# The first norm of batch 0 in two halves, with K apart from V, in a one-core adaLN block

## The chip, the cores and the metric

One core of one Trainium2 chip runs the whole kernel. The metric is the device time of one execution in microseconds (us); three runs are shown for the kernel before, with their median. One more execution was taken with the hardware profiler, and every row below comes from that one.

## The reference

A transformer block with adaptive layer norm. x is [2, 512, 256] (two batches b, 512 tokens, 256 channels), c is [2, 256]; everything is float32.

```
mod = (silu(c) @ wmod).reshape(2, 6, 1, 256)
sa, ca, ga, sb, cb, gb = mod[:, 0] ... mod[:, 5]        # ga, gb: kept at least 0.25 away from 0
h = layernorm(x) * (1 + ca) + sa
q, k = elu(h Wq^T) + 1, elu(h Wk^T) + 1;  v = h Wv^T    # 16 heads of 16
kv = k^T v per head;  z = 1 / (q . sum(k) + 1e-6)
x = x + ga * ((q kv z) Wo^T)
h = layernorm(x) * (1 + cb) + sb
x = x + gb * down(silu(gate(h)) * up(h))                # 704 hidden units, int weights with scales
```

## The kernel before

The kernel is written engine by engine, with semaphores set by hand: TensorE (PE) multiplies and turns tiles, VectorE (DVE), ScalarE (ACT) and GpSimd (POOL) do the elementwise work, SyncE (SP) issues the loads and stores. Each engine runs its list of work in the order in which it is written, and a wait holds up all that stands behind it on that engine. The tokens of a batch are four tiles of 128 (NT = 4), the channels two chunks of 128 (KC = 2); batch 0 is tiles 0 to 3 and batch 1 tiles 4 to 7.

Products have nearly float32 accuracy: an operand is split into a part rounded to float32r (`_hi`) and the remainder (`_lo`), and a product is hi·hi + lo·hi + hi·lo. So each operand has to be turned by PE into PSUM, rounded by ACT into `_hi` (`hi_of`, L471), and subtracted by DVE into `_lo` (`lo_of`, L651).

The eight PSUM banks are handed out in a fixed circular order (`psum_order`, L55); PE waits for the last reader of a bank's earlier content (`wait_free`).

The start of the kernel, in its order on each engine:

- SP (L349): x of batch 0 in two halves, Wk, Wv, then the columns of wmod for the first norm in two pieces (`load_wm(0, ...)`), Wq, x of batch 1, the rest of wmod, Wo, and the FFN's weights. ACT's own queue loads c as columns, in two non-contiguous loads (L461).
- PE (L1067): 12 warm-up products (L1069), the turning of Wk and Wv by chunk (L1075), the product of silu(c) with wmod (`modulation`, L889), the turning of the normed x of batch 0, four tiles at once (`h_transposed(0, 0)`, L912), the turning of the modulation (L896), the turning of Wq, and then K and V together for batch 0 (`kv_project_first`): hi·hi for all four tiles (L935), then the two low products (L941). Behind them come `h_transposed(0, 1)` for batch 1, q of batch 0, the modulation's second part, and K and V of batch 1.
- DVE (L797): statistics of batch 0's four tiles, xn (L627) for all four, the low parts of Wk and Wv (L657), the modulation's copy (L668, L669), then chunk 1 of h (`h_split`, L630: h rounded, h whole, remainder L648), and only then the statistics of batch 1 (L606).
- ACT: silu(c) (L464), the high parts of Wk and Wv, chunk 0 of h (`h_out`, L508), the high part of Wq; then exp and x + 1 for the feature map of K and the copy of V (`kv_out`), half of batch 1's xn (L505), and so on.
- POOL: rstd by a power (L400), chunk 0's remainder (`h_low`, L415), and the FFN weights' conversion (L407).

The rest of the kernel (attention, output projection, second norm, FFN) is not changed but for the names of its semaphores' counts.

## Time and profile before

| what | value |
|---|---|
| runs of the kernel before | 92.89, 93.14, 93.19 us, median 93.14 us |
| the profiled execution: time, and span of the core | 92.76 us, 90.8 us |
| busy: PE, weight loads, DVE, ACT, POOL | 80.6, 69.9, 70.3, 47.9, 36.2 us |

The span runs from the first to the last instruction of the profile; the execution's time holds some 2 us more around it. Engines are written as above; PEld is PE's loading of the stationary operand, SPq and ACTq are the issuing of DMAs. L12 is line 12 of the kernel. In a row of the timeline the first number is the start, the second the length from the first to the end of the last of the merged instructions, and the bracket says how long the engine was idle before and what released it. The clock (PEclk) is the share of TensorE's 2.4 GHz that was granted.

### The profile page before, as it was taken

What the parts mean: (1) busy time and instruction counts of PE and PEld (TensorE: products, weight loads), DVE (VectorE), ACT (ScalarE), POOL (GpSimd) and SP (SyncE); (2) the same over time, 40 slices, a digit from 0 to 9 for tenths busy, and PEclk for the clock granted to TensorE, in tenths of its full rate; (3) what the DMA queues carried; (4) which work ended last, traced back from release to release, by engine and by line L of the source; (5) the groups of instructions that cost most, each with busy time, mean ns of one, the idle gap of its engine ahead of it and who ended that gap; (6) DMA issues with size and microseconds to landing.
All of it is one profiled execution on the core that took longest, in us unless ns stands there. A gap on an engine that the chain in (4) does not pass through costs nothing.

```text
span 90.8 us, 1579 instructions
## 1 busy us (share of the span) xinstructions
PE 80.6 (89%) x545; PEld 69.9 (77%) x545; DVE 70.3 (77%) x167; ACT 47.9 (53%) x96; POOL 36.2 (40%) x47
## 2 busy tenths in 40 slices
PE   5947698999789999989999994999999999999960
PEld 5935566586478989969989893888888899899950
DVE  2357899969795375979999499499999999748680
ACT  1304493895867888993249994565633232320000
POOL 6021050928999000000004050456928168994300
PEclk9999999999999999999999999999999999999997
DMA  1899999990000000000000000000000000013142
GB/s 27 222 343 372 410 367 307 316 247 0 0 0 4 4 0 0 0 0 7 0 0 0 0 7 7 0 7 0 0 4 0 0 0 0 0 61 112 46 165 85
DMA packets 7945, 7.08 MB, mean 78 GB/s; under 512 B 2944, under 2 KB 6912, under 8 KB 7936
## 3 DMA queue, kind: packets, MB, share of 16 engines
q1 hardware_dynamic: 7392, 6.96, 24.4%
q8 instruction: 6, 0.10, 0.4%
q10 hardware_dynamic: 544, 0.00, 0.3%
q14 instruction: 3, 0.02, 0.1%
HBM read 5.91 MB, written 1.05 MB: 77 GB/s over the span
## 4 chain that ended last, share of the span: by engine, by line
PE 65%; DVE 13%; DMA 6%; ACT 5%; issue 5%; SPq 2%; POOL 1%; ACTq 0%
PE bank L871 25%; PE bank L1024 22%; PE bank L1062 6%; DMA wm<-in_L_wmod 6%; PE bank L881 4%; PE bank L912 3%; DVE act_lo L648 2%; ACT exp_ring L487 2%; DVE k_tok L696 2%; DVE stats L606 1%; PE bank L889 1%; DVE xn L727 1%; ACT inc_ring L488 1%; POOL rstd L400 1%; SPq L338 1%
## 5 line engine op out<-in xcount | busy, mean ns | idle before, releaser
L422 POOL TENSOR_TENSOR work<-inc_ring,work 128x512 fp32r<-128x512 f32 x10 | 13.0, 1300 | 8.0 <-DVE work L783 8.0
L537 ACT ACTIVATE exp_ring<-bank,sgT 128x512 f32<-128x512 f32 (+1 forms) x12 | 8.2, 685 | 14.9 <-PE bank L1024 10.8
L400 POOL TENSOR_TENSOR rstd<-var_eps,neg_half 128x4 f32<-128x4 f32 x4 | 4.1, 1016 | 27.2 <-DVE var_eps L615 27.2
L1024 PE MATMUL bank<-act_hi,ffn_hi 128*128 128x512 f32 x44 | 13.5, 396 | 1.3 <-issue 1.3
L1024 PE MATMUL bank<-act_lo,ffn_hi 128*128 128x512 f32 x44 | 13.3, 391 | 0.0
L779 DVE SCALAR_TENSOR_TENSOR inc_ring<-bank,suT,exp_ring 128x512 f32<-128x512 f32 (+1 forms) x12 | 9.0, 747 | 2.0 <-ACT exp_ring L537 1.3
L871 PE MATMUL bank<-work,act_hi 128*128 128x256 f32 (+1 forms) x48 | 10.4, 325 | 0.1
L1024 PEld LDWEIGHTS bank<-act_hi,ffn_hi 128*128 128x128 f32 x44 | 7.9, 188 | 2.9 <-issue 1.5
L415 POOL TENSOR_TENSOR act_lo<-h_full,act_hi 128x512 fp32r<-128x512 f32 x4 | 6.0, 1488 | 10.4 <-ACT h_full L517 10.4
L1024 PEld LDWEIGHTS bank<-act_lo,ffn_hi 128*128 128x128 f32 x44 | 8.3, 188 | 1.8
L783 DVE CAST work<-inc_ring 128x512 fp32r<-128x512 f32 (+1 forms) x12 | 8.2, 681 | 0.4
L487 ACT ACTIVATE exp_ring<-bank 128x256 f32<-128x256 f32 (+1 forms) x12 | 5.4, 453 | 5.3 <-PE bank L871 2.3
L871 PEld LDWEIGHTS bank<-work,act_hi 128*128 128x128 f32 x48 | 7.3, 190 | 1.1 <-issue 0.3
L606 DVE BATCH_NORM_STATS2 stats<-x_tok 128x6 f32<-128x256 f32 x16 | 5.9, 416 | 2.8 <-DMA x_tok<-in_L_attn_x 2.7
L407 POOL TENSOR_SCALAR work<-w_int 128x512 fp32r<-128x512 int32 x9 | 6.6, 749 | 0.7 <-DMA w_int<-in_L_ffn_wq_up 0.7
L696 DVE SCALAR_TENSOR_TENSOR k_tok<-exp_ring,inc_ring 128x256 f32<-128x256 f32 x8 | 5.0, 639 | 1.8 <-ACT inc_ring L488 1.7
L871 PEld LDWEIGHTS bank<-ffn_hi,work 128*128 128x128 f32 x44 | 5.8, 189 | 0.3
L871 PE MATMUL bank<-ffn_hi,work 128*128 128x256 f32 x44 | 5.9, 283 | 0.0
L477 ACT ACTIVATE ffn_hi<-bank 128x512 fp32r<-128x512 f32 x9 | 4.9, 615 | 1.6 <-PE bank L881 1.6
L871 PE MATMUL bank<-work,act_lo 128*128 128x256 f32 (+1 forms) x24 | 5.7, 318 | 0.0
L488 ACT ACTIVATE inc_ring<-bank 128x256 f32<-128x256 f32 (+1 forms) x12 | 5.4, 453 | 0.0
L1062 PE MATMUL bank<-ffn_hi,work 128*128 128x256 f32 x44 | 5.4, 283 | 0.0
(97 smaller groups left out, 169.7 us busy)
## 6 DMA issues: line engine op xcount, KB each, us to landing
x_tok<-in_L_attn_x SPq DMA_DIRECT2D x4, 256.0 KB, 4.5
wm<-in_L_wmod SPq DMA_DIRECT2D x1, 1024.0 KB, 7.8
out<-qT SPq DMA_DIRECT2D x8, 128.0 KB, 1.8
w_int<-in_L_ffn_wq_down SPq DMA_DIRECT2D x1, 704.0 KB, 9.1
w_int<-in_L_ffn_wq_gate SPq DMA_DIRECT2D x1, 640.0 KB, 9.6
w_int<-in_L_ffn_wq_up SPq DMA_DIRECT2D x1, 640.0 KB, 10.3
wm<-in_L_wmod SPq DMA_DIRECT2D x2, 256.0 KB, 5.0
w_nat<-in_L_attn_Wk SPq DMA_DIRECT2D x1, 256.0 KB, 4.4
```

Source lines behind the costliest of these rows:

```text
L407: pool.tensor_scalar(nat_blocks(ffn_nat, j), nat_blocks(w_int, j), -float(ZERO_POINT), 1.0, ALU.add, ALU.mult).then_inc(ffn_nat_ready, 1)
L422: pool.tensor_tensor(gu_lo[b][:, m, :], gu_ring[:, i % RING, :], gu_hi[b][:, m, :].bitcast(F32), ALU.subtract).then_inc(gu_lo_ready, 1)
L487: act.activation(exp_ring[:, i % RING, 0:width], src, ACT.Exp).then_inc(exp_ready, 1)
L488: return act.activation(inc_ring[:, i % RING, 0:width], src, ACT.Copy, bias=1.0).then_inc(inc_ready, 1)
L537: last = act.activation(silu_ring[r, i % RING, :], ps("gate", b, m)[r, :], ACT.Silu, scale=sgT[r, m:m + 1])
L606: dve.bn_stats(stats[:, n, :], x_tok[:, n, :]).then_inc(bn_done, 1)
L696: dve.scalar_tensor_tensor(to, exp_ring[:, i % RING, 0:width], 1.0, inc_ring[:, i % RING, 0:width], ALU.min, ALU.max).then_inc(phi_ready, 1)
L779: last = dve.scalar_tensor_tensor(gu_ring[r, i % RING, :], up, suT[r, m:m + 1], silu_ring[r, i % RING, :], ALU.mult, ALU.mult)
L783: dve.tensor_copy(gu_hi[b][r, m, :], gu_ring[r, i % RING, :]).then_inc(gu_hi_ready, 1)
L871: last = pe.matmul(dst, lhsT, rhs, start=i == 0, stop=i == len(pairs) - 1)
L1024: last = pe.matmul(ps(name, b, m)[:, :], up_weight(weight, names.index(name), k, m), act[:, k, tok], start=step is steps[0], stop=step is ...
L1062: last = pe.matmul(ps("down", 1, t)[:, 0:C], lhsT, rhs, start=m == 0 and i == 0, stop=m == MC - 1 and i == len(pairs) - 1)
```

## The change

- The five norms become units (`NORM_UNITS`): batch 0's first norm is two units of two token tiles (units 0 and 1), batch 1's first norm is unit 2, the second norms are units 3 and 4. DVE takes the statistics of both halves first, each with its own variance and rstd, then xn of unit 0. xn of unit 1 is made by POOL.
- K and V have banks and high and low parts of their own: Wk is turned whole, then Wv, and the products of tiles 0 and 1 go in pieces of K and V (`kv_project_halves`) as operands become ready. Tiles 2 and 3, and those of batch 1, follow whole, the h-low products last (`kv_project_late`).
- SP loads the first norm's columns of wmod in one piece, ahead of Wk and Wv.
- c is loaded as four rows of 128; ACT takes silu of the rows, PE turns them, and DVE copies the result into `cs_wide`. That copy is now the first thing that DVE does after its constants.
- The warm-up is 4 products, then the turning of c, then 3 more. An Exp on one column comes behind the silu, so that its table is loaded there.
- On DVE the low parts of Wk and Wv come behind the first half of h; h's chunk 1 is rounded from the whole h in SBUF by a copy, no longer from PSUM.

```diff
-WARM_UP = 12
+WARM_UP = 4, 3
 H_LOW_AT = 2
+NORM_UNITS = (0, 0, 2), (0, 2, 4), (0, 4, 8), (1, 0, 4), (1, 4, 8)
...
-    order = [("warm", 0)]
-    order += [("wkvT", k) for k in range(KC)] + [("mod", 0)]
-    order += [("hT", 0, 0, k) for k in range(KC)] + [("wqT", 0)]
-    order += [("kv", t) for t in range(NT)]
-    order += [("hT", 0, 1, k) for k in range(KC)]
+    order = [("warm", 0), ("cT", 0), ("mod", 0), ("wkT", 0)]
+    order += [("hT", 0, k) for k in range(KC)] + [("wvT", 0)]
+    order += [("kv", t) for t in range(2)]
+    order += [("hT", 1, k) for k in range(KC)] + [("wqT", 0)]
+    order += [("kv", t) for t in range(2, NT)]
+    order += [("hT", 2, k) for k in range(KC)]
...
+        def xn_maker(u, n):
+
+            first, end = NORM_UNITS[u][1:]
+            if u < 2:
+                return 2 * u
+            return int(n >= (first + end) // 2)
...
-            load_x(0)
+            for half in range(2):
+                load_x(0, half)
+            load_wm(0, SA, GA)
             load_w(1, Wk)
             load_w(2, Wv)
-            load_wm(0, SA, CA)
-            load_wm(0, CA, GA)
             load_w(0, Wq)
-            load_x(1)
+            for half in range(2):
+                load_x(1, half)
...
             pool.wait_ge(const_ready, 1)
-            rstd_of(0, 0)
-            h_low(0, 0)
-            rstd_of(0, 1)
+            rstd_of(0)
+            rstd_of(1)
+            pool.wait_ge(neg_mean_ready, 1)
+            for n in range(*NORM_UNITS[1][1:]):
+                pool.tensor_scalar(xn[:, n, :], x_tok[:, n, :], rstd[:, n:n + 1], neg_mean[:, n:n + 1],
+                                   ALU.mult, ALU.add).then_inc(xn_ready[2], 1)
+            h_low(0)
+            h_low(1)
+            rstd_of(2)
             pool.wait_ge(pads_ready, 1)
             for j in range(NPIECE):
                 weight_hi(j)
                 if j == H_LOW_AT:
-                    h_low(0, 1)
+                    h_low(2)
...
-            for b in range(B):
-                act.dma_start(cT[:, b, :], c[b].rearrange("(k p) -> p k", p=P), allow_slow_non_contiguous=True).then_inc(c_in, 16)
-            act.wait_ge(c_in, 16 * B)
-            act.wait_ge(cs_zeroed, 1)
-            act.activation(cs_wide[:, :, 0:B], cT[:].rearrange("p b k -> p k b"), ACT.Silu).then_inc(cs_ready, 1)
+            act.dma_start(c_rows[:], c.rearrange("b (k p) -> (b k) p", p=P)).then_inc(c_in, 16)
+            act.wait_ge(c_in, 16)
+            act.activation(cs_rows[:], c_rows[:], ACT.Silu).then_inc(cs_rows_ready, 1)
+            act.wait_ge(const_ready, 1)
+            act.activation(table_probe[:], neg_half[:, 0:1], ACT.Exp).then_inc(table_probed, 1)
...
+            def h_high(u, k):
+
+                norm, first, end = NORM_UNITS[u]
                 scale, shift = ((CA, SA), (CB, SB))[norm]
+                b = first // NT
                 act.wait_ge(mod_copied, 2 * (norm + 1))
-                wait_filled(act, "hT", norm, b, 0)
-                act.activation(act_hi[:, 0, b * T:(b + 1) * T], ps("hT", norm, b, 0)[:, :], ACT.Identity,
-                               bias=modT[:, shift, b:b + 1], scale=modT[:, scale, b:b + 1]).then_inc(h_hi_ready[0], 1)
-                if norm or b:
-                    act.wait_ge(h_lo_ready[0], norm * B + b)
-                act.activation(h_full[:, 0, :], ps("hT", norm, b, 0)[:, :], ACT.Identity, bias=modT[:, shift, b:b + 1],
-                               scale=modT[:, scale, b:b + 1]).then_inc(h_full_ready[0], 1)
+                wait_filled(act, "hT", u, k)
+                act.activation(act_hi[:, k, unit_columns(u)[0]], ps("hT", u, k)[:, 0:(end - first) * P], ACT.Identity,
+                               bias=modT[:, shift + k, b:b + 1], scale=modT[:, scale + k, b:b + 1]).then_inc(h_hi_ready[k], 1)
+
+            def h_whole(u):
+
+                norm, first, end = NORM_UNITS[u]
+                scale, shift = ((CA, SA), (CB, SB))[norm]
+                b = first // NT
+                if u > 1:
+                    act.wait_ge(h_lo_ready[0], u)
+                act.activation(h_full[:, 0, unit_columns(u)[1]], ps("hT", u, 0)[:, 0:(end - first) * P], ACT.Identity,
+                               bias=modT[:, shift, b:b + 1], scale=modT[:, scale, b:b + 1]).then_inc(h_full_ready[0], 1)
...
-            for k in range(KC):
-                hi_of(w_hi_ready, wkv_hi[:, k, :], "wkvT", k)
             mod_rows_out(0)
-            h_out(0, 0)
+            hi_of(w_hi_ready, wkv_hi[:, :, 0:C], "wkT", 0)
+            h_high(0, 0)
+            h_whole(0)
+            hi_of(w_hi_ready, wkv_hi[:, :, C:2 * C], "wvT", 0)
+            h_high(1, 0)
+            h_whole(1)
             hi_of(w_hi_ready, wq_hi, "wqT", 0)
             for t in range(2):
                 kv_out(t)
-            normalise(0, 1)
+            normalise(2)
             kv_out(2)
-            h_out(0, 1)
+            h_high(2, 0)
+            h_whole(2)
             kv_out(3)
...
+            def normalise(u):
+
+                some = slice(*NORM_UNITS[u][1:])
+                dve.wait_ge(rstd_ready, u + 1)
+                if u:
                     dve.scalar_tensor_tensor(neg_mean[:, some], mean_var[:, some, 0], -1.0, rstd[:, some],
                                              ALU.mult, ALU.mult).then_inc(neg_mean_ready, 1)
-                for n in range(b * NT, b * NT + (NT if first else NT // 2)):
-                    dve.tensor_scalar(xn[:, n, :], x_tok[:, n, :], mean_var[:, n, 0:1], rstd[:, n:n + 1],
-                                      ALU.subtract, ALU.mult).then_inc(xn_ready[0], 1)
-
-            def h_split(norm, b):
-
+                for n in range(*NORM_UNITS[u][1:]):
+                    if xn_maker(u, n) == 0:
+                        dve.tensor_scalar(xn[:, n, :], x_tok[:, n, :], mean_var[:, n, 0:1], rstd[:, n:n + 1],
+                                          ALU.subtract, ALU.mult).then_inc(xn_ready[0], 1)
+
+            def h_split(u):
+
+                norm, first, end = NORM_UNITS[u]
                 scale, shift = ((CA, SA), (CB, SB))[norm]
-                i = norm * B + b
+                b = first // NT
+                tok, own = unit_columns(u)
                 dve.wait_ge(mod_copied, 2 * (norm + 1))
-                wait_filled(dve, "hT", norm, b, 1)
-                if i:
-                    dve.wait_ge(h_lo_ready[1], i)
-                high = act_hi[:, 1, b * T:(b + 1) * T]
-                if i == 0:
-                    dve.tensor_scalar(high, ps("hT", norm, b, 1)[:, :], modT[:, scale + 1, b:b + 1],
-                                      modT[:, shift + 1, b:b + 1], ALU.mult, ALU.add).then_inc(h_hi_ready[1], 1)
-                dve.tensor_scalar(h_full[:, 1, :], ps("hT", norm, b, 1)[:, :], modT[:, scale + 1, b:b + 1],
+                wait_filled(dve, "hT", u, 1)
+                if u > 1:
+                    dve.wait_ge(h_lo_ready[1], u)
+                dve.tensor_scalar(h_full[:, 1, own], ps("hT", u, 1)[:, 0:(end - first) * P], modT[:, scale + 1, b:b + 1],
                                   modT[:, shift + 1, b:b + 1], ALU.mult, ALU.add).then_inc(h_full_ready[1], 1)
-                dve.wait_ge(h_full_ready[1], i + 1)
-                if i:
-                    dve.tensor_copy(high, h_full[:, 1, :]).then_inc(h_hi_ready[1], 1)
-                dve.wait_ge(h_hi_ready[1], i + 1)
-                dve.tensor_tensor(act_lo[:, 1, b * T:(b + 1) * T], h_full[:, 1, :],
-                                  act_hi[:, 1, b * T:(b + 1) * T].bitcast(F32), ALU.subtract).then_inc(h_lo_ready[1], 1)
+                dve.wait_ge(h_full_ready[1], u + 1)
+                dve.tensor_copy(act_hi[:, 1, tok], h_full[:, 1, own]).then_inc(h_hi_ready[1], 1)
+                dve.wait_ge(h_hi_ready[1], u + 1)
+                dve.tensor_tensor(act_lo[:, 1, tok], h_full[:, 1, own],
+                                  act_hi[:, 1, tok].bitcast(F32), ALU.subtract).then_inc(h_lo_ready[1], 1)
...
+            wait_filled(dve, "cT", 0)
+            dve.wait_ge(cs_zeroed, 1)
+            dve.tensor_copy(cs_wide[:, :, 0:B], ps("cT", 0)[:, 0:B * KC].rearrange("p (b k) -> p k b", b=B)
+                            ).then_inc(cs_ready, 1)
             for half in range(2):
                 sums(0, 0, half)
-            statistics(0, 0)
-            normalise(0, 0)
-            for k in range(KC):
-                lo_of(w_hi_ready, k + 1, w_lo_ready, wkv_lo[:, k, :], wkv_hi[:, k, :], "wkvT", k)
+                statistics(half)
+            normalise(0)
+            normalise(1)
             modulation_copied(0)
-            h_split(0, 0)
+            h_split(0)
+            lo_of(w_hi_ready, 1, w_lo_ready, wkv_lo[:, :, 0:C], wkv_hi[:, :, 0:C], "wkT", 0)
+            lo_of(w_hi_ready, 2, w_lo_ready, wkv_lo[:, :, C:2 * C], wkv_hi[:, :, C:2 * C], "wvT", 0)
+            h_split(1)
             for half in range(2):
                 sums(0, 1, half)
-            statistics(0, 1)
+            statistics(2)
             lo_of(w_hi_ready, KC + 1, w_lo_ready, wq_lo, wq_hi, "wqT", 0)
             phi(k_tok[:, 0, :], C)
-            normalise(0, 1)
+            normalise(2)
             phi(k_tok[:, 1, :], C)
-            h_split(0, 1)
+            h_split(2)
...
+            def kv_project_halves(tiles):
+
+
+                for t in tiles:
                     wait_free(pe, "kv", t)
-                    for i, (lhsT, rhs) in enumerate(kv_pairs(t)[:KC]):
-                        pe.matmul(ps("kv", t)[:, :], lhsT, rhs, start=i == 0, stop=False)
-                pe.wait_ge(w_lo_ready, KC)
-                h_split(0)
-                for t in range(NT):
-                    others = kv_pairs(t)[KC:]
-                    for i, (lhsT, rhs) in enumerate(others):
-                        last = pe.matmul(ps("kv", t)[:, :], lhsT, rhs, start=False, stop=i == len(others) - 1)
-                    fills(last, "kv", t)
+
+                def part(t, cols, k, act, weight, start=False, stop=False):
+                    return pe.matmul(ps("kv", t)[:, cols], act[:, k, t * P:(t + 1) * P], weight[:, k, cols],
+                                     start=start, stop=stop, skip_group_check=True)
+
+                keys, values = slice(0, C), slice(C, 2 * C)
+                for k in range(KC):
+                    pe.wait_ge(h_hi_ready[k], 1)
+                pe.wait_ge(w_hi_ready, 1)
+                for t in tiles:
+                    for k in range(KC):
+                        part(t, keys, k, act_hi, wkv_hi, start=k == 0)
+                h_transposed(1)
+                pe.wait_ge(w_hi_ready, 2)
+                for t in tiles:
+                    for k in range(KC):
+                        part(t, values, k, act_hi, wkv_hi)
+                h_low_there(0, (1,))
+                for t in tiles:
+                    part(t, slice(0, 2 * C), 1, act_lo, wkv_hi)
+                pe.wait_ge(w_lo_ready, 1)
+                for t in tiles:
+                    for k in range(KC):
+                        part(t, keys, k, act_hi, wkv_lo)
+                h_low_there(0, (0,))
+                for t in tiles:
+                    part(t, slice(0, 2 * C), 0, act_lo, wkv_hi)
+                pe.wait_ge(w_lo_ready, 2)
+                for t in tiles:
+                    part(t, values, 0, act_hi, wkv_lo)
+                    fills(part(t, values, 1, act_hi, wkv_lo, stop=True), "kv", t)
+
+            def kv_project_late(n, u):
+
+                wait_free(pe, "kv", n)
+                tok = slice(n * P, (n + 1) * P)
+                for k in range(KC):
+                    pe.wait_ge(h_hi_ready[k], u + 1)
+                    pe.matmul(ps("kv", n)[:, :], act_hi[:, k, tok], wkv_hi[:, k, :], start=k == 0, stop=False)
+                for k in range(KC):
+                    pe.matmul(ps("kv", n)[:, :], act_hi[:, k, tok], wkv_lo[:, k, :], start=False, stop=False)
+                for k in reversed(range(KC)):
+                    h_low_there(u, (k,))
+                    last = pe.matmul(ps("kv", n)[:, :], act_lo[:, k, tok], wkv_hi[:, k, :], start=False, stop=k == 0)
+                fills(last, "kv", n)
...
-            for _ in range(WARM_UP):
+            for _ in range(WARM_UP[0]):
+                pe.matmul(ps("warm", 0)[:, 0:P], ones[:], ones[:], start=True, stop=True)
+            pe.wait_ge(const_step, 4)
+            pe.wait_ge(cs_rows_ready, 1)
+            fills(pe.transpose(ps("cT", 0)[:, 0:B * KC], cs_rows[:], ident[0:B * KC, 0:B * KC]), "cT", 0)
+            for _ in range(WARM_UP[1]):
                 last = pe.matmul(ps("warm", 0)[:, 0:P], ones[:], ones[:], start=True, stop=True)
             fills(last, "warm", 0)
-            pe.wait_ge(const_ready, 4)
+            pe.wait_ge(cs_ready, 1)
+            pe.wait_ge(wm_in[0], 16)
+            modulation(0, range(SA, GA))
             pe.wait_ge(w_in[1], 16)
+            fills(transposed(("wkT", 0), [w_nat[:, 1, o, k * P:(k + 1) * P] for k in range(KC) for o in range(KC)]), "wkT", 0)
+            modulation_turned(0)
+            h_transposed(0)
             pe.wait_ge(w_in[2], 16)
-            for k in range(KC):
-                fills(transposed(("wkvT", k), [w_nat[:, w, o, k * P:(k + 1) * P] for w in (1, 2) for o in range(KC)]), "wkvT", k)
-            pe.wait_ge(cs_ready, 1)
-            pe.wait_ge(wm_in[0], 2 * 16)
-            modulation(0, range(SA, GA))
-            h_transposed(0, 0)
-            modulation_turned(0)
+            fills(transposed(("wvT", 0), [w_nat[:, 2, o, k * P:(k + 1) * P] for k in range(KC) for o in range(KC)]), "wvT", 0)
+            kv_project_halves(range(2))
             pe.wait_ge(w_in[0], 16)
             fills(transposed(("wqT", 0), [w_nat[:, 0, o, k * P:(k + 1) * P] for k in range(KC) for o in range(KC)]), "wqT", 0)
-            pe.wait_ge(w_hi_ready, KC)
-            for ready in h_hi_ready:
-                pe.wait_ge(ready, 1)
-            kv_project_first()
-            h_transposed(0, 1)
+            for t in range(2, NT):
+                kv_project_late(t, 1)
+            h_transposed(2)
             pe.wait_ge(w_lo_ready, KC + 1)
             for o in range(KC):
                 q_project(0, o)
             pe.wait_ge(wm_in[1], 16)
             modulation(1, [*range(GA, SB), *range(GB, GB + KC)])
-            h_split(1)
             for t in range(NT):
-                kv_project(NT + t)
+                kv_project_late(NT + t, 2)
                 if t == 0:
                     modulation_turned(1)
```

## Rows read from the trace of the kernel before

**Rows 1.** The chain of work that ended last, whole span: start us, us, what.

```profile
3.19 5.12 DMA wm<-in_L_wmod
...
10.53 0.81 DVE act_hi L640
...
12.09 1.80 DVE act_lo L648
...
13.89 1.31 DVE stats L606 x4
...
15.77 1.02 POOL rstd L400
...
25.60 5.99 PE bank L871 x34
...
82.41 5.29 PE bank L1062 x44
```

**Rows 2.** Timeline, PE, 6 to 20 us: start us, us, engine line op, [idle before <-releaser].

```profile
6.95 1.07 PE L881 MATMUL bank<-ident,w_nat 128*128 128x128 f32 x8 [1.43 <-DMA w_nat<-in_L_attn_Wv]
...
8.45 0.64 PE L889 MATMUL bank<-wm,cs_wide 128*32 128x128 f32 x16 [0.44 <-DMA wm<-in_L_wmod]
...
9.02 1.09 PE L912 MATMUL bank<-ident,xn 128*128 128x128 f32 x8
...
9.95 0.27 PE L896 MATMUL bank<-ident,mod_rows 128*128 128x128 f32 x1
...
17.38 0.63 PE L941 MATMUL bank<-work,act_hi 128*128 128x512 f32 x2
...
18.26 1.10 PE L912 MATMUL bank<-ident,xn 128*128 128x128 f32 x8 [0.25 <-DVE xn L627]
```

**Rows 3.** Timeline, SP's queue: the issues of Wv and of wm's two pieces.

```profile
2.16 0.47 SPq L338 DMA_DIRECT2D w_nat<-in_L_attn_Wv  x1
...
2.68 0.98 SPq L347 DMA_DIRECT2D wm<-in_L_wmod  x2
```

**Rows 4.** Issues to landing, us: Wv (median); wm's three loads (by tile).

```profile
w_nat<-in_L_attn_Wv SPq DMA_DIRECT2D x1, 256.0 KB, 4.6
...
DMA to landing us min/median/max: 4.9/5.1/7.8
```

**Rows 5.** One line by shape, DVE's L696: duration ns min/median/max, starts, forms.

```profile
L696 DVE SCALAR_TENSOR_TENSOR k_tok<-exp_ring,inc_ring x8: 414/454/1512, 16.2 to 30.6; 128x256 f32<-128x256 f32 x8
L696 DVE SCALAR_TENSOR_TENSOR qT<-exp_ring,inc_ring x4: 681/877/1092, 24.2 to 37.5; 128x512 f32<-128x512 f32 x4
```

**Rows 6.** Timeline, DVE, POOL and ACT around batch 0's split and batch 1's.

```profile
5.37 0.21 ACT L464 ACTIVATE cs_wide<-cT 128x4 f32<-128x4 f32 x1 [2.23 <-DMA cT<-in_L_c]
...
8.59 1.28 DVE L657 TENSOR_TENSOR work<-bank,work 128x512 fp32r<-128x512 f32 x2
...
12.05 1.30 POOL L415 TENSOR_TENSOR act_lo<-h_full,act_hi 128x512 fp32r<-128x512 f32 x1 [4.80 <-ACT h_full L517]
...
12.48 1.28 ACT L487 ACT_TABLE_LOAD   x1
...
15.25 0.38 ACT L487 ACTIVATE exp_ring<-bank 128x256 f32<-128x256 f32 x1 [1.49 <-PE bank L941]
...
18.68 0.62 POOL L407 TENSOR_SCALAR work<-w_int 128x512 fp32r<-128x512 int32 x1 [0.71 <-DMA w_int<-in_L_ffn_wq_up]
...
20.30 0.43 DVE L646 CAST act_hi<-h_full 128x512 fp32r<-128x512 f32 x1
...
20.77 0.69 DVE L648 TENSOR_TENSOR act_lo<-h_full,act_hi 128x512 fp32r<-128x512 f32 x1
```

**Rows 7.** Windows, end: us, PE, PEld, DVE, ACT, POOL busy (x), PEclk, DMA share, GB/s.

```profile
87.00:88.00 1.00, 0.69 (x6) 0.48 (x5) 0.70 (x2) 0.00 (x0) 0.00 (x0) 1.00 0.51 170
...
89.00:90.00 1.00, 0.00 (x0) 0.00 (x0) 0.00 (x0) 0.00 (x0) 0.00 (x0) 0.78 0.39 131
```

**Rows 8.** Weight loads of the warm-up matmuls, line L1069: duration ns min/median/max.

```profile
L1069 PEld LDWEIGHTS bank<-ones x24: 192/333/333, 1.1 to 5.1; 128*128 128x128 f32 x24
```

More of the change, by code:

```diff
@@ L76, in psum_order @@
     order += [("ffnT", j) for j in FFN_FILL[2]]
-    order += [("pass", 1)] + [("hT", 1, 0, k) for k in range(KC)] + [("wo", 1, p) for p in range(NT // 2)]
+    order += [("pass", 1)] + [("hT", 3, k) for k in range(KC)] + [("wo", 1, p) for p in range(NT // 2)]
     for b in range(B):
@@ L81, in psum_order @@
             if (b, m) == (0, H1_AT):
-                order += [("hT", 1, 1, k) for k in range(KC)]
+                order += [("hT", 4, k) for k in range(KC)]
             if b == 1 and m >= MC - NT:
@@ L307, in last_read, with unit_columns, xn_made @@
                     "count": lambda _: (count_ready, 1)}[kind](*i)
+        def unit_columns(u):
+            first, end = NORM_UNITS[u][1:]
+            at = first % NT
+            return slice(first * P, end * P), slice(at * P, (at + end - first) * P)
+        def xn_maker(u, n):
+            first, end = NORM_UNITS[u][1:]
+            if u < 2:
+                return 2 * u
+            return int(n >= (first + end) // 2)
+        def xn_made(u, n):
+            by = xn_maker(u, n)
+            return sum(1 for v in range(u + 1) for i in range(*NORM_UNITS[v][1:])
+                       if xn_maker(v, i) == by and (v < u or i <= n))
         def on_vector(b, t):
@@ L338, in load_w, with load_x @@
                 sp.dma_start(w_nat[:, i, :, :], w.rearrange("(k p) c -> p k c", p=P)).then_inc(w_in[i], 16)
[L340 to L343 removed]
+            def load_x(b, half):
+                t = slice(half * NT // 2, (half + 1) * NT // 2)
+                sp.dma_start(x_tok[:, b * NT:(b + 1) * NT, :][:, t, :], x_dram[b][:, t, :]).then_inc(x_in[b][half], 16)
             def load_wm(i, first, end):
@@ L578, in _ @@
             ffn_out(FFN_FILL[2][0])
-            h_out(1, 0)
+            h_high(3, 0)
+            h_whole(3)
             for j in FFN_FILL[2][1:]:
@@ L606, in sums, with statistics @@
                     dve.bn_stats(stats[:, n, :], x_tok[:, n, :]).then_inc(bn_done, 1)
-            def statistics(norm, b):
-                i = norm * B + b
-                for t in range(NT):
-                    n = b * NT + t
-                    dve.wait_ge(bn_done, i * NT + t + 1)
+            def statistics(u):
+                first, end = NORM_UNITS[u][1:]
+                before = sum(v[2] - v[1] for v in NORM_UNITS[:u])
+                for n in range(first, end):
+                    dve.wait_ge(bn_done, before + n - first + 1)
@@ L845, in _ @@
                 sums(1, 1, half)
-            statistics(1, 1)
+            statistics(4)
             dve.wait_ge(count_ready, 1)
```

118 lines of the change are left out of this document (54 added, 64 removed).

## Prediction

> **What bounds the kernel now.** I read the chain of waits first: from 25.6 us on it is nearly all PE [rows 1], and nothing there is changed, so the change is worth what it takes off the start. There the chain runs from the landing of wm through DVE: h of batch 0 from 10.53, its remainder, and then batch 1's statistics from 13.89, whose rstd and xn release PE [rows 1]. The timeline of PE shows the same from its side: K and V of batch 0 end at 17.38 + 0.63 = 18.01, and the turning of batch 1 starts at 18.26 after a wait of 0.25 for DVE's xn [rows 2]. So PE and DVE reach that point almost together. A change that shortens PE alone gains nothing there; what it gains must come from DVE's list ahead of batch 1's statistics.
>
> **The loads.** A load lands by what lies ahead of it: Wv, in fourth place, at 2.16 + 4.6 = 6.8, wm's first piece, in fifth, at 2.68 + 4.9 = 7.6, and its second, in sixth, at 3.19 + 5.12 = 8.31 [rows 1, 3, 4]. With wm in third and fourth place I put it at 6.8, Wk at 7.6 and Wv at 8.3. wm is then 1.5 earlier. One issue less brings every later issue on SP forward by half of 0.98 [rows 3], which I cost at nothing, because the loads behind are limited by their queue.
>
> **From wm to h.** The modulation started 0.14 after the landing and takes 0.64 [rows 1, 2]: 6.95 to 7.6. Wk's four turnings, now between it and the modulation's own turning, start at 7.75, one per (1.07 - 0.27)/7 = 0.115 [rows 2]. The modulation's turning follows at 8.2, and four turnings of x, 3 x 0.115 + 0.27 = 0.62, end at 8.93. From the turning of the modulation to the first operation on h it took 10.53 - 9.95 = 0.58 [rows 1, 2], so it is ready at 8.8, and h can start at 8.95: 1.58 earlier.
>
> **DVE from h to batch 1's statistics.** Before: 13.89 - 10.53 = 3.36. Now for each half: h whole, the copy, the remainder. DVE's L696 took 0.414 at 256 columns and 0.681 at 512 [rows 5], so I take 0.27 off the 512-wide rows: h whole 0.81 - 0.27 = 0.54, the remainder 0.69 - 0.27 = 0.42; the copy lies between 0.22 and 0.43, and I take 0.29 [rows 1, 6]. A half is 1.25, two are 2.5. The low parts of Wk and Wv, 1.28 together at 8.59 [rows 6], lay under the wait for the modulation; that cover is gone, so they count in full. 3.8 in all puts the statistics at 12.75.
>
> To this comes what POOL does to DVE. At 12.09 DVE's remainder took 1.80 beside POOL's, which had started 0.04 sooner and took 1.30; at 20.77 the same operation took 0.69 [rows 1, 6]. So a meeting cost 1.1 at full width, about 0.6 at half. Two can happen. In the first half DVE's remainder starts near 9.85, while ACT needs two passes for chunk 0 (0.5 each; a 256-wide pass without scale took 0.38 [rows 6]), so that POOL starts near 10.0: DVE is first, 0. In the second half K's four half-width products start at 9.9 and the turning of x ends at 10.95; ACT's two passes release POOL near 12.0, and DVE's copy is due at 8.95 + 1.25 + 1.28 + 0.54 = 12.0 too. I take one meeting: statistics at 13.35. The bounds are 12.75 and, with two, 13.95. The Trainium skill (SBUF — State Buffer, Who interferes with whom) says that a DVE operation with two SBUF inputs, or a wide copy, is shut out while a GpSimd operation that reads SBUF holds their shared port; the pair 1.80 and 0.69 agrees, and by it both meetings are possible and the sum is 13.35 to 13.95.
>
> **The sum.** 13.35 - 13.89 is -0.54. The steps from there to batch 1's turning (rstd at 1.02, xn, ACT's two tiles) are unchanged, so that turning starts at 17.7. PE is there sooner: a 512-wide product takes 0.23 (two in 0.46, the row's 0.63 less the tail), 24 of them 5.5, with eight turnings 0.9: 9.9 + 6.4 = 16.3. The 1.7 us that PE gains becomes a wait of 1.4. Behind the turning all engines follow it, and one thing does not: POOL's third weight piece waits for a DMA until 18.68 and ends at 19.3 [rows 6], and batch 1's remainder comes behind it. That is due at 20.8 less the gain, so gains up to 1.5 pass. The profiled execution's 92.76 becomes 92.2; the median of the runs is 0.4 above that execution, so 92.6.
>
> **Edits that I cost at nothing.** POOL now makes two rstds and two tiles of xn: 2 x 1.02, which is the price at four columns and the upper end [rows 1], and at most 2 x 0.62, the price of a 512-wide pass [rows 6]. PE needs the second half at 10.4. If c lands as late as now, at 5.37 [rows 6], DVE's statistics start at 6.05 and take 0.95 a half (0.65, and half of 15.77 - 13.89 - 1.31 = 0.57 for the variances [rows 1]); POOL then ends near 10.4, so that even this end costs nothing. Without the cover, the two tiles would cost up to 1.2. The table load of 1.28, which lay in ACT's wait that ended at 15.25 [rows 6], goes behind the silu: at that late end too it ends by 6.9, ahead of ACT's first work at 7.6. The wait for the turned c now stands ahead of all of DVE's statistics. At the late end the first half's statistics, rstd and two xn (0.95 + 1.02 + 0.82, xn at the 256-wide 0.41 [rows 5]) end at 8.85, where x is turned from 8.3: from 0 to +0.5, and I take 0, since c comes in one load of rows and not in two of columns. Batch 1's K and V begin with the high parts and no longer wait for POOL first, but PE waits there for ACT anyway.
>
> **The rivals.**
> *No collision* (the DVE list at its shortest): 12.75, that is -1.1, time 92.0. For it: the two engines are due within 0.1 of each other, and either may be first. It takes DVE winning twice in a row.
> *Nothing left*: two meetings, or c late, or wm not sooner because the larger load takes as long as its two pieces: +0.1 to -0.2, time 93.1. For it: the low parts and the second half stand on the one engine that bounds this stage.
> *The clock falls* (the other side). Twelve warm-up products become four, a wait for c, and three: PE ends near 4.6 and is idle until 6.95, 2.3 us; before, the gap was 1.43 [rows 2], and no turning behind it ran slowly. At the end of the span PE's last product ended at 82.41 + 5.29 = 87.70 and the mean granted clock of 89 to 90 is 0.78 [rows 1, 7], so that it fell from 2.4 to 1.2 GHz near 89.6, 1.9 us after PE's last work. The warm-up's own weight loads took 0.333 early and 0.192 late [rows 8]: 1.73 times. The steps of PE ahead of h (0.64 + 0.46 + 0.12 + 0.62 = 1.84) would take up to 1.34 longer, and h, with DVE's whole list, would come later by that: -0.54 + 1.34 = +0.8, time 93.9; with two thirds of it +0.4, time 93.5. It decides when over 0.74 of those 1.84 us run at the lower level. Against it: the busy work until 4.6 may carry the clock past 7. The Trainium skill (TensorE: Matmul & The Clock Gate, Why this matters for your kernels) warns that idle gaps between bursts of products return the array to half its rate; by that rule the time is this rival's, and rows 7 show such a fall, though after the last product only.
>
> **How the numbers follow.** A measurement of this kernel can tell 0.3%, 0.28 us, from no change. The forecast (one meeting, -0.3 to -0.9) gets 0.38, no collision 0.15, nothing left 0.21, the clock 0.26. The first two are faster: 0.53; slower is the clock's: 0.26; the rest is 0.21. The likeliest case alone is 92.2 to 92.9. The range reaches down to 91.8, which takes in most of the second case, and up to 93.8, most of the fourth; about 0.1 is left out above and less than that below.
>
> **What would show it.** Right: wm's product starts near 7.0; DVE's first operation on h near 9.0, batch 1's statistics near 13.4, with one of DVE's 256-wide copies or remainders 0.6 longer than its twin; PE waits over 1 us for xn ahead of batch 1's turning, and from there on each row is about 0.5 sooner. Wrong: PEclk below 1.00 between 5 and 12, or turnings of Wk apart by 0.2; statistics of batch 1 at 13.9 or later; or a wait behind 18 us that swallows the gain, on POOL's weight pieces above all.

## The result, and the profile after

The change made the kernel slower: 94.83 us (94.30 to 95.66, four runs) against 93.16 (92.89 to 93.35), a ratio of 1.017 with a 95% interval of 1.013 to 1.022. A ratio in this text compares the undisturbed executions of two kernels, a median takes all of them. The profiled execution took 94.56 us with a span of 92.7, 1.8 and 1.9 more than the one of before.

The timeline of PE in the kernel after, which answers to [rows 2]:

```profile
3.30 1.65 PE L1156 MATMUL bank<-ones 128*128 128x128 f32 x6
7.33 1.08 PE L941 MATMUL bank<-wm,cs_wide 128*32 128x128 f32 x16 [2.38 <-DMA wm<-in_L_wmod]
8.34 1.12 PE L933 MATMUL bank<-ident,w_nat 128*128 128x128 f32 x4
9.25 0.42 PE L948 MATMUL bank<-ident,mod_rows 128*128 128x128 f32 x1
9.46 1.06 PE L958 MATMUL bank<-ident,xn 128*128 128x128 f32 x4
...
11.77 1.19 PE L982 MATMUL bank<-work,act_hi 128*128 128x256 f32 x4 [0.39 <-DVE act_hi L692]
...
19.33 1.10 PE L958 MATMUL bank<-ident,xn 128*128 128x128 f32 x8 [0.29 <-DVE xn L676]
```

PE was idle from 4.95 to 7.33, and then everything was slow: the modulation's product took 1.08 instead of 0.64, four turnings of Wk 1.12, four of x 1.06. Batch 1's turning came at 19.33, 1.07 later than in [rows 2]; the forecast was 17.7. The weight loads show the pace best. Two rows, of the warm-ups' second line and of the tile w_nat up to 14 us (ns, shortest/median/longest of one):

```profile
L1156 PEld LDWEIGHTS bank<-ones x6: 287/333/333, 3.3 to 4.3; 128*128 128x128 f32 x6
```
```profile
L933 PEld LDWEIGHTS bank<-ident,w_nat x8: 183/230/230, 8.3 to 10.7; 128*128 128x128 f32 x8
```

The six loads of the last three warm-ups have 287 to 333, as the slow ones in [rows 8], none the 192 of a fast one. Wk's and Wv's eight take 183 to 230. In the kernel before, the same tile's loads have a median of 141:

```profile
L881 PEld LDWEIGHTS bank<-ident,w_nat x12: 139/141/143, 6.9 to 10.3; 128*128 128x128 f32 x12
```

K's first products, at 11.77, still took 1.19, which were 0.71 in experiment 7. So TensorE was at the lower of its two levels, 1.2 GHz, through the whole of this stage. The granted clock doesn't tell it, neither in the page nor in the windows, whose columns are those of [rows 7]:

```profile
8.00:9.00 1.00, 1.00 (x11) 0.66 (x4) 0.00 (x0) 0.28 (x1) 0.03 (x1) 1.00 1.07 388
9.00:10.00 1.00, 1.00 (x7) 1.00 (x6) 0.23 (x2) 0.51 (x1) 0.00 (x0) 1.00 1.07 404
```

It reads 1.00 here all the same, so the pace has to be read from instructions of known size. The DMA issues (KB each, us to landing) answer to [rows 4]:

```profile
wm<-in_L_wmod SPq DMA_DIRECT2D x1, 512.0 KB, 5.5
w_nat<-in_L_attn_Wk SPq DMA_DIRECT2D x1, 256.0 KB, 5.8
```

wm was issued at 1.69 and landed at 7.19, where the forecast had 6.8; Wk, issued at 2.16, near 8.0, where it had 7.6. DVE and POOL, which answer to the second half of [rows 1]:

```profile
10.63 0.54 DVE L689 TENSOR_SCALAR h_full<-bank,modT 128x256 f32<-128x256 f32 x1 [0.69 <-PE bank L958]
...
11.54 0.98 DVE L694 TENSOR_TENSOR act_lo<-h_full,act_hi 128x256 fp32r<-128x256 f32 x1
12.45 1.28 DVE L703 TENSOR_TENSOR work<-bank,work 128x512 fp32r<-128x512 f32 x2
...
14.54 0.43 DVE L694 TENSOR_TENSOR act_lo<-h_full,act_hi 128x256 fp32r<-128x256 f32 x1
14.88 1.40 DVE L655 BATCH_NORM_STATS2 stats<-x_tok 128x6 f32<-128x256 f32 x4
```
```profile
11.52 0.73 POOL L442 TENSOR_TENSOR act_lo<-h_full,act_hi 128x256 fp32r<-128x256 f32 x1 [3.48 <-ACT h_full L560]
```

h starts at 10.63 (forecast 8.95). The remainder at 11.54 took 0.98 and its twin at 14.54 took 0.43: POOL's remainder had begun 0.02 sooner. The low parts between them took the 1.28 of the forecast. Batch 1's statistics start at 14.88, 1.0 later than in [rows 1]. The end of the chain has one thing more:

```profile
52.51 0.29 issue
52.79 3.06 PE bank L923 x24
55.86 1.76 issue
```

The same view of the kernel before:

```profile
51.45 0.11 issue
...
54.54 1.31 issue
55.85 5.75 PE bank L1024 x24
```

PE's wait ahead of its first FFN product, marked issue (no event in the trace releases it), is 1.76 where it was 1.31, and the one at 52.51 is 0.29 for 0.11. So 1.07 at batch 1's turning became 1.24 at 52.79, 1.77 at the first FFN product (57.62 against 55.85), and 1.84 at the last products (84.25 against 82.41 in [rows 1]).

### The profile page after: what moved, and what is told of

It reads as the page before. It is cut to its first block, busy times and chain, and to the rows that moved or that the text cites. A ratio compares the mean times of both kernels' runs of the same rounds, so it can differ in the third digit from the quotient of the medians.

```text
span 92.7 us, 1595 instructions
## 1 busy us (share of the span) xinstructions
PE 82.1 (89%) x544; PEld 71.6 (77%) x544; DVE 70.3 (76%) x171; ACT 48.7 (53%) x99; POOL 38.1 (41%) x51
## 4 chain that ended last, share of the span: by engine, by line
PE 70%; ACT 8%; DVE 7%; DMA 6%; issue 5%; SPq 1%; DVEq 0%; ACTq 0%
PE bank L1106 22%; PE bank L923 20%; PE bank L933 6%; DMA wm<-in_L_wmod 6%; PE bank L1144 6%; PE bank L982 4%; PE bank L958 3%; ACT exp_ring L520 2%; ACT inc_ring L521 2%; PE bank L941 2%; DVE k_tok L742 2%; PE bank L1018 2%; PE bank L1023 2%; PE bank L1020 2%; DVE xn L773 1%
## 5 line engine op out<-in xcount | busy, mean ns | idle before, releaser
L427 POOL TENSOR_TENSOR rstd<-var_eps,neg_half 128x4 f32<-128x4 f32 (+1 forms) x5 | 4.5, 909 | 25.0 <-DVE var_eps L664 25.0
L442 POOL TENSOR_TENSOR act_lo<-h_full,act_hi 128x512 fp32r<-128x512 f32 (+1 forms) x5 | 6.4, 1271 | 11.8 <-ACT h_full L560 11.8
L923 PEld LDWEIGHTS bank<-ffn_hi,work 128*128 128x128 f32 x44 | 5.8, 191 | 0.3
L923 PE MATMUL bank<-work,act_hi 128*128 128x256 f32 x32 | 5.5, 286 | 0.3 <-issue 0.3
L1144 PEld LDWEIGHTS bank<-ffn_hi,work 128*128 128x128 f32 x44 | 5.4, 192 | 0.0
L958 PE MATMUL bank<-ident,xn 128*128 128x128 f32 x32 | 5.0, 299 | 0.3 <-DVE xn L676 0.3
```

Source lines behind the costliest of these rows:

```text
L923: last = pe.matmul(dst, lhsT, rhs, start=i == 0, stop=i == len(pairs) - 1)
L958: last = pe.transpose(ps("hT", u, k)[:, at:at + P], xn[:, n, k * P:(k + 1) * P], ident[:])
L1144: last = pe.matmul(ps("down", 1, t)[:, 0:C], lhsT, rhs, start=m == 0 and i == 0, stop=m == MC - 1 and i == len(pairs) - 1)
```

## The experiments

**1. Longer warm-ups in the changed kernel.**

```
-WARM_UP = 4, 3
+WARM_UP = 6, 11
```

> The changed kernel with 6 and 11 warm-up products in place of 4 and 3, so that PE works until the wm load lands. Theory C (PE's clock stayed at the lower level until about 12.9 us): weight loads of Wk's turning at 0.14 and not 0.23, the modulation's product 0.64 and not 1.08, DVE's first operation on h near 9.4 and not 10.63, batch 1's statistics near 13.7 and not 14.88, time about 1.2 below the changed kernel, 93.4 (93.0 to 93.9). Rival D (the clock only hid behind DVE's longer list and the later loads): weight loads shorter, but time within 0.4 of the changed kernel's 94.8.

Measured: 93.31 us (91.94 to 94.65) against 93.39 on the same chip, ratio 0.989 (0.983 to 0.995); the changed kernel had 1.017. PE's timeline:

```profile
7.63 0.64 PE L941 MATMUL bank<-wm,cs_wide 128*32 128x128 f32 x16 [0.54 <-DMA wm<-in_L_wmod]
8.27 0.65 PE L933 MATMUL bank<-ident,w_nat 128*128 128x128 f32 x4
...
17.26 1.09 PE L958 MATMUL bank<-ident,xn 128*128 128x128 f32 x8
```

The product is back at 0.64, Wk's turnings are at 0.65, although wm landed later than in the changed kernel, at 7.49. h starts at 9.58, batch 1's statistics at 13.27, its turning 1.00 ahead of [rows 2]. That settles the start. Behind it PE's wait ahead of the first FFN product was 2.12 and the clock fell:

```profile
55.35 1.64 PE L1106 MATMUL bank<-act_hi,ffn_hi 128*128 128x512 f32 x4 [2.12 <-issue]
```
```profile
56.00:57.00 1.00, 1.00 (x4) 0.81 (x3) 0.33 (x2) 0.00 (x0) 0.53 (x1) 0.50 0.00 0
```

From that product to the last group of products it took 28.23 (55.35 to 83.58), in the changed kernel, whose clock did not fall there, 26.63 (57.62 to 84.25): 1.6 lost. So this one execution (93.80) is no faster, and the runs fall into two groups, 91.9 to 92.8 with a mean granted clock of 0.996 to 1.00, and 93.8 to 94.7 with 0.98.

**2. Shorter warm-ups in the kernel before**, nothing else.

```
-WARM_UP = 12
+WARM_UP = 7
```

> The kernel before with 7 warm-up products in place of 12, nothing else changed. Theory C: PE's weight loads stay at 0.23 or more in the first turnings, DVE's first operation on h comes about 0.7 to 1.3 later than 10.53, time 0.8 to 1.5 above the kernel before. Rival D: the time stays within 0.3 of the kernel before.

Measured: 95.06 us, ratio 1.019 (1.013 to 1.025). Its warm-up loads all took 288 to 338, but the loads of Wk's and Wv's turnings took 138 to 143 from 7.0 to 7.5. So the clock rose around the gap from 4.43 to 7.00, in which PE was idle. The windows show its fall behind that:

```profile
7.00:8.00 1.00, 1.00 (x8) 0.90 (x8) 0.68 (x3) 0.33 (x1) 0.29 (x1) 0.85 1.08 371
8.00:9.00 1.00, 0.83 (x14) 0.56 (x16) 1.00 (x4) 0.86 (x2) 0.00 (x0) 0.50 1.08 383
...
11.00:12.00 1.00, 0.89 (x8) 0.65 (x6) 0.47 (x3) 0.24 (x1) 0.00 (x0) 0.95 1.00 395
```

h starts at 11.76 (10.53 in [rows 1]) and batch 1's statistics at 15.04 (13.89). The warm-up alone, cut in the old kernel, costs about what the whole change cost, by a clock that falls instead of one that has not risen.

**3. No Exp behind the silu.**

```
-            act.activation(table_probe[:], neg_half[:, 0:1], ACT.Exp).then_inc(table_probed, 1)
```

> The changed kernel without the Exp on one column behind the silu (its table load goes back to ahead of the first feature map). Theory C: wm still lands near 7.2 and Wk near 8.3, time within 0.4 of the changed kernel. Rival T (the table load at 3.0 to 4.3 us holds up the loads, whose rate fell to 137 GB/s at 4 to 5 us): wm lands near 6.8 and Wk near 7.6, and the time falls by about 0.5.

Measured: 95.89 us (95.28 to 97.59), ratio 1.024 (1.018 to 1.031) to the kernel before. wm landed at 7.26 instead of 7.19, so the table's load doesn't delay the transfers. It came back where its wait was before, on ACT's path:

```profile
16.64 1.28 ACT L518 ACT_TABLE_LOAD   x1
```

The first k_tok that waits behind it moved from 17.52 to 18.70, and batch 1's turning from 19.33 to 20.55. The early table load is a good part of the change, and the forecast's nothing for it holds.

**4. wm behind Wk and Wv again**, in the changed kernel.

```
-            load_wm(0, SA, GA)
             load_w(1, Wk)
             load_w(2, Wv)
+            load_wm(0, SA, GA)
```

> The changed kernel with wm's first load back behind Wk and Wv (one piece still). If wm's landing releases the chain (as the sum had it): wm near 8.5, h later by 1.2, time 0.8 to 1.3 above the changed kernel. Rival W (Wk, whose turnings stand between the modulation and its own turning, bounds the stage as much): Wk lands near 6.9, h only 0.2 to 0.6 later, time within 0.5 of the changed kernel.

Measured: 96.75 us (95.90 to 98.08). wm was then there at 8.7, the modulation's product started 1.53 later, and batch 1's turning came at 21.31, 1.98 behind the changed kernel. wm's landing does release the chain, so its early place is worth more than 1 us.

**5 to 7. No branch** at the start of the FFN: in the kernel before, in the changed one, and in that with warm-ups of 6 and 11. All three leave out the second path, for wide weights, which these inputs don't take.

```
-            wide = pe.value_load(wide_count[0:1, 0:1])
-            with pe.If(wide > 0):
-                ffn(True)
-            with pe.Else():
-                ffn(False)
+            ffn(False)
```

> The kernel before without the branch at the start of the FFN, on PE and on DVE (it leaves out the second path, for wide weights, which these inputs do not take). Theory (PE's stall of 1.31 us ahead of its first FFN product, marked issue, is the branch): that stall goes, down to 0.2 or less, the rows behind it are 1.1 to 1.3 us sooner, time about 92.0 against 93.2. Rival (PE waits there for something else, or the stall is made up of work that only moves): the rows behind the FFN's start stay where they are, time within 0.3 of the kernel before.

> The changed kernel without the branch (the path for wide weights left out, as in the run beside it). Theory: PE's stall of 1.76 us goes, time about 93.0, so that what is left between the two kernels without a branch is the start alone, 1.0 to 1.25 us (1.07 at the turning of batch 1). Rival (the later FFN start has another cause): the rows behind the FFN's start stay 1.6 to 1.8 us behind those of the kernel without the change, and the two without a branch differ by 1.6 or more.

> The changed kernel with warm-ups of 6 and 11, without the branch (the path for wide weights left out). Theory (with the clock held up the new order is sooner by some 1.3 us at the FFN's start, and what took that back was the stall of 2.12 us at the branch and the clock that fell in it): stall 0.2 or less, granted clock 1.00 through 53 to 60 us, first FFN products at the pace of before (5.75 us for the stretch that took 7.34), time about 90.7, 1.3 below the kernel before without a branch. Rival (the clock falls there for another reason, such as the earlier work): the stretch 55 to 60 still shows a granted clock near 0.50 and the time is 92 or more.

Measured, on one chip, where the kernel before had a median of 94.08 (92.84 to 95.82): 92.93 (92.77 to 93.02, ten runs) for the old order, 94.06 (92.28 to 94.99) for the changed one, 91.98 (91.53 to 92.34) with the longer warm-ups. In all three PE goes from the last product of the projection into the FFN without a wait; in the first:

```profile
54.07 0.40 PE L868 MATMUL bank<-work,act_hi 128*128 128x256 f32 x2
54.30 1.10 PE L1021 MATMUL bank<-act_hi,ffn_hi 128*128 128x512 f32 x4
```

The wait is the branch, as the theory had it. Its price is another than both expected: the last products start at 82.44, in [rows 1] at 82.41, since DVE, which starts the second norm's h at 51.74 in this run and at 51.54 in the kernel before, then ends last. In the old order what goes with the branch is the spread of 3 us. Between kernels without it the medians differ by +1.13 for the change as it is and by -0.95 with longer warm-ups. Only the second is clear, as all four runs of the seventh lie below the fifth's ten. Those of the sixth still spread over 2.7 us, on both sides of the fifth's, and the sixth's ratio to the kernel before is 1.010 (0.996 to 1.025).

The fifth shows one thing more. It has the old order's twelve warm-up products, and these are its loads:

```profile
L1066 PEld LDWEIGHTS bank<-ones x24: 288/333/333, 1.1 to 6.0; 128*128 128x128 f32 x24
```

All of them are slow, while the same products in [rows 8] had loads of 192 from 4.2 on; yet the turnings that follow at 7.16 took 1.07, as in [rows 2]. So the moment at which the clock rises differs between executions of one list of work.

The profiled execution of the sixth, 92.28, is the fastest of its four, and shows why. Its weight loads (warm-ups, wm, w_nat) and windows:

```profile
L1153 PEld LDWEIGHTS bank<-ones x6: 287/333/333, 3.3 to 4.3; 128*128 128x128 f32 x6
```
```profile
L938 PEld LDWEIGHTS bank<-wm,cs_wide x16: 106/109/110, 7.0 to 7.3; 128*32 128x32 f32 x16
```
```profile
L930 PEld LDWEIGHTS bank<-ident,w_nat x8: 137/187/231, 7.7 to 9.4; 128*128 128x128 f32 x8
```
```profile
7.00:8.00 1.00, 0.98 (x19) 0.71 (x20) 0.16 (x1) 0.28 (x1) 0.72 (x2) 1.00 1.09 387
8.00:9.00 1.00, 1.00 (x9) 1.00 (x8) 0.23 (x2) 0.60 (x1) 0.37 (x1) 0.73 1.09 400
9.00:10.00 1.00, 0.99 (x5) 0.59 (x3) 0.72 (x2) 0.97 (x2) 0.00 (x0) 0.50 1.04 406
...
11.00:12.00 1.00, 1.00 (x8) 1.00 (x7) 1.00 (x3) 0.00 (x0) 0.00 (x0) 0.56 1.04 390
```

The same short warm-ups at the same slow pace, but wm's loads behind the gap have 109, where the changed kernel had a median of 164: the clock rose while PE was idle between 4.95 and 6.97, and fell again between 8 and 9. Here it is on record, 0.50 where w_nat's loads take up to 231. wm landed at 6.87, h came at 9.25, batch 1's statistics at 13.60, its turning at 18.08. That is close to the forecast's own case (6.8, 8.95, 13.35, 17.7). That its -0.51 against the old order's profiled 92.79 meets the -0.54 of the sum is in part luck: batch 1's turning gained 0.37 (18.45 in the fifth).

In the seventh, batch 1 arrives early, at 17.31 against 18.45 in the fifth, but the second modulation's turning, 25.15 against 25.46, keeps 0.31 of the 1.14. DVE and POOL show the loss:

```profile
19.36 0.87 DVE L692 CAST act_hi<-h_full 128x512 fp32r<-128x512 f32 x1
20.27 1.75 DVE L694 TENSOR_TENSOR act_lo<-h_full,act_hi 128x512 fp32r<-128x512 f32 x1
```
```profile
19.34 0.62 POOL L434 TENSOR_SCALAR work<-w_int 128x512 fp32r<-128x512 int32 x1 [1.42 <-DMA w_int<-in_L_ffn_wq_up]
20.18 1.30 POOL L442 TENSOR_TENSOR act_lo<-h_full,act_hi 128x512 fp32r<-128x512 f32 x1 [0.22 <-ACT h_full L560]
```

DVE's cast of batch 1 (0.43 in the first experiment) meets POOL's weight piece, its remainder (0.69) POOL's remainder: 1.50 more in all.

**8 and 9. wm's first load in two pieces**, with warm-ups of 6 and 11 and with those of the change.

```
-            load_wm(0, SA, GA)
+            load_wm(0, SA, CA)
+            load_wm(0, CA, GA)
```

> The changed kernel with warm-ups of 6 and 11 and the branch, and wm's first load in two pieces again (as before the change), still ahead of Wk and Wv. Theory (a load lands by its bytes and what lies ahead of it, so two pieces land as one does): the second piece lands at 7.4 to 7.7, as the one load did at 7.49, time as with one load (92 to 94). Rival (one larger load starts or ends slower than two): the last piece lands at 6.9 to 7.0 and mod starts 0.4 to 0.6 sooner, and K, V and h with it.

> The changed kernel with one edit: wm's first load in two pieces, as before the change. Theory (the merging of the two loads is itself a cost: one load of 512 KB landed 5.5 to 5.8 after its issue, two of 256 KB 3.8 to 4.3): the last piece lands at 6.0 to 6.2 instead of 7.19, PE's gap ahead of the modulation shrinks from 2.38 to 1.1 to 1.3, the modulation starts at 6.2 to 6.4, batch 1's turning 1.0 to 1.5 sooner than in the changed kernel, time 93.0 to 93.8. Rival (the clock alone decides, and the earlier landing is given back while PE runs at its lower level until 12.9): h starts at 9.6 or later, time 94.3 or more.

Measured: 93.48 (91.18 to 94.78) and 94.78 (92.29 to 96.23), in a spread that tells nothing of a load. The landings do; in the ninth:

```profile
wm<-in_L_wmod SPq DMA_DIRECT2D x2, 256.0 KB, 4.4
```

4.4 is the mean of the two. I had taken such a figure of the eighth run for that of the last piece, and the ninth's expectation rests on that mistake: the shorter took 3.9, so the second, issued at 2.16, landed 4.9 later, near 7.1, and PE took it up at 7.25. In the eighth run the second took 4.3 and landed near 6.5. One load landed at 6.9 to 7.5 (mean 7.2) in six traces, the second of two at 6.5 to 7.1 (mean 6.9) in four: by the means, an estimate from ranges that overlap, merging them costs 0.3. The ninth's theory fell, the eighth's rival holds for the landing, not for its price, as PE was still at its warm-ups until 7.5.

**10 and 11. Two pieces, warm-ups of 6 and 8**, which end near wm's landing; in the second Wk's turning also goes behind the turning of x.

> The changed kernel with wm's first load in two pieces and warm-ups of 6 and 8, so that they end near 6.2. Theory (load and clock are the two causes): PE's gap ahead of the modulation under 0.4, the modulation's product 0.64 and Wk's turning 0.65 as in the kernel before, h from 8.3 to 8.7, batch 1's statistics 12.2 to 12.6, its turning 16.3 to 16.7; time 92.0 to 92.6 with the stall at the FFN's start as in the kernel before. Rival (what is gained at the start is lost to waits behind it, for ACT and POOL near 20 us): the turning of the second modulation stays at 25 and the time within 0.5 of the kernel before.

> As the run with warm-ups of 6 and 8 and wm in two pieces, and Wk's turning moved behind the first half's turning of x on PE. Theory (Wk, which lands at 7.2, holds back h, which needs only wm): h starts 0.5 to 0.7 sooner than in that run, near 7.8, batch 1's statistics and turning by the same, time 0.3 to 0.6 less. Rival (xn from DVE and POOL, or Wk's low parts on DVE, become late): h is sooner, batch 1's statistics are not, time the same within 0.3.

Measured: 92.04 us (91.22 to 93.50, four runs), ratio 0.982 (0.974 to 0.990), and 92.68 (92.11 to 95.33), ratio 0.991 (0.987 to 0.996), against a median of 93.58. The tenth beats both kernels.

```profile
7.19 0.65 PE L942 MATMUL bank<-wm,cs_wide 128*32 128x128 f32 x16
7.85 0.66 PE L934 MATMUL bank<-ident,w_nat 128*128 128x128 f32 x4
...
16.84 1.10 PE L959 MATMUL bank<-ident,xn 128*128 128x128 f32 x8
...
24.66 0.33 PE L949 MATMUL bank<-ident,mod_rows 128*128 128x128 f32 x1 [1.80 <-ACT mod_rows L503]
```

h at 9.16 and batch 1's statistics at 12.85 are later than expected by the landing (7.0, not 6.1); the turning gains 1.42 on [rows 2], of which 0.61 is left at the second modulation (25.27 before), by the same meeting as in the seventh. The eleventh's h came only 0.04 sooner, as the modulation, not Wk, ends last there. Then DVE waited 0.46 for ACT ahead of the second of the low parts of Wk and Wv, and one of its remainders met POOL's (0.88 for 0.43), so that batch 1's statistics came at 13.81, 0.96 later than in the tenth: its theory fell, and its rival of late low parts holds for half of that.

**12. The changed kernel once more.**

> The changed kernel once more, unchanged, for a second trace. Theory (in some executions the clock rises while PE is idle after the short warm-ups, in others only near 12.9, and this with the stall at the FFN's start makes the spread): the times spread over 1 us or more as in the run without the branch (92.3 to 95.0), and the trace shows either weight loads of Wk at 0.14 and h near 9.3, or at 0.23 and h near 10.6, with wm landing 6.9 to 7.3 in both. Rival (every execution is like the one already seen): loads of 0.23, h at 10.6 and batch 1's turning at 19.3 within 0.15.

Measured: 94.70 us (93.22 to 97.97, ten runs) against 93.58 (92.82 to 96.04), ratio 1.006 (0.998 to 1.014). So the loss of 1.7% did not repeat in full: the medians are 1.1 apart, the ratio cannot be told from 1. Its trace repeats the first one: wm at 6.9, the modulation's product as slow as before, h at 10.34, turning at 19.43, 1.73 at the branch.

```profile
7.03 1.08 PE L941 MATMUL bank<-wm,cs_wide 128*32 128x128 f32 x16 [2.08 <-DMA wm<-in_L_wmod]
```

The spread, which the theory wanted, is there, the other kind of start is not in this execution.

## Why the prediction was wrong

The forecast was 92.6 with a range to 93.8; the result is beyond its upper end, and on the side of the rival *the clock falls*, which had 0.26.

**The clock.** The prediction said of this rival: "Against it: the busy work until 4.6 may carry the clock past 7." That is the step that failed. From the modulation's product to h it took

| kernel | warm-ups end | product to h |
|---|---|---|
| after, twice; experiments 3 and 4 | 4.95 | 3.30, 3.31; 3.31, 3.31 |
| after without branch; wm in two pieces | 4.95 | 2.25, 2.62 |
| 6 and 11, three times; 6 and 8 | 6.97 or later | 1.95, 1.99, 1.91; 1.97 |

Between 3.30 and the 1.97 of experiment 10 lie 1.33; the rival's price was up to 1.34. So the rival's price was right, and both executions of the changed kernel paid it in full: the clock was low through all of those steps. Of six executions with the short warm-ups four did, the other two in part. Its chance was mis-sized, and its 93.9 fell short of 94.83 by terms that follow (the load, the FFN's start). How the clock came to be low was put wrong too: the rival has a clock that had risen and falls in the gap, but here the seven products had ended before it rose at all. The slow early loads in [rows 8] could have said so. The Trainium skill (TensorE: Matmul & The Clock Gate, Why this matters for your kernels) warns of idle gaps between bursts of products. Experiment 2 shows such a fall, to 0.50 at 8 us, behind 2.57 us without work; in the changed kernel the clock was low before the gap began, so that by this rule the time came out nearer, but in part by luck.

**The loads.** 6.8 for wm and 7.6 for Wk were read off the places in the queue; 7.19 and 8.0 were measured, and 6.9 to 7.5 for wm over six traces. The term was mis-sized by 0.4. In the changed kernel Wk's later landing cost nothing. PE's weight loads paused for 0.38 ahead of its turning, and the trace puts that down to Wk; but the pause is the same in experiment 4, where Wk had landed near 5.9, almost 4 us before its turning. First the changed kernel, then experiment 4:

```profile
8.34 0.72 PEld L933 LDWEIGHTS bank<-ident,w_nat 128*128 128x128 f32 x4 [0.38 <-DMA w_nat<-in_L_attn_Wk]
```
```profile
9.87 0.72 PEld L933 LDWEIGHTS bank<-ident,w_nat 128*128 128x128 f32 x4 [0.38 <-issue]
```

**DVE's list.** 3.8 without a meeting, 4.4 with one, 5.0 with two: measured 3.7 in four traces with longer warm-ups (experiments 1, 7, 8 and 10, no meeting), 4.25 in the changed kernel and 4.35 in experiment 6 (one), 4.64 to 4.70 in experiments 3, 4, 9 and 12 (two). Right, and so is the price of the first meeting, 0.55 (0.98 against 0.43); the second cost 0.40 to 0.45. The Trainium skill (SBUF — State Buffer, Who interferes with whom) has the copies and two-input operations shut out in this way; the pairs agree (0.98 against 0.43, and experiment 7's cast, 0.87 against 0.43).

**The sum of the start.** 10.63 - 8.95 is 1.68 (0.39 from the load, about 1.3 from the clock), the list 4.25 for 4.4: statistics at 14.88 rather than 13.35. The carry from there to batch 1's turning, 4.37 before, held at 4.45.

**Edits at nothing.** c was turned and copied by DVE at 3.41; POOL's two rstds took 0.72 and 0.80 and its two xn ended at 8.04, before PE needed them; the table load ended at 4.28. All three hold, the last by experiment 3.

**Behind 18 us.** "Gains up to 1.5 pass" did not hold: in the two runs that came 1.14 and 1.42 sooner, 0.31 and 0.61 were left, by DVE's and POOL's meeting at 19 to 22. In the changed kernel it had no part. What I did not have at all is the start of the FFN: 1.31 became 1.76 and 0.11 became 0.29, 0.63 in all. Over eleven traces with the branch that wait is 1.25 to 2.48; with the same list of PE it was 1.76, 1.73, 1.99, 1.25 and 1.52 (the changed kernel twice, experiments 3, 4 and 9). Why one execution has 1.3 and another 2 stays open, and with it whether those 0.63 belong to the change. The prediction's 0.3% for what a measurement can tell did not hold either: 19 runs of the kernel before on one chip lay between 92.82 and 96.04.

## What to carry to other kernels

Before warm-up work is cut, read from more than one trace when the weight loads reach their fast pace (from 4.2 us here, or not by 6.0 with the same list) and when the first real product can start; the warm-ups have to cover both, and a load that lands 1.1 sooner doesn't make up for 1.3 lost to slow products behind it. Price a clock rival in full over every PE step on the path, and give it the larger chance where warm-ups are cut and the gap behind them grows. An edit that makes one engine earlier is checked for what it will meet there: in experiments 7 and 10 DVE's batch 1 came upon POOL's weight pieces, and half or more of a gain was given back.

## What the hardware showed that I had not expected

- The granted clock reads 1.00 up to 12 us in the changed kernel, although its weight loads took 230 ns, as long as those of experiment 6 under a recorded 0.50.
- The clock rose with PE idle for most or all of the time (experiments 6 and 9: the last slow warm-up load starts at 4.3, the last product ends at 4.95, the next is at full pace at 7.0 and 7.25), while it stayed low in four other executions with the same start.
- PE's branch costs 1.25 to 2.48 of waiting, and with 2.12, 1.99 and 2.48 the clock fell behind it, which cost 1.6 until the last products (28.23, 28.23 and 28.22 for 26.63); without the branch ten runs of the old order lie within 0.25 us.
